# Half-quarter stores and loads of x, and logit products for eight chunks at a time out of twelve buffers

## What was changed

Every quarter of x is now stored and loaded in two halves of two tiles, with one semaphore for each half's store; the reload of a half is issued one store later. `xT` has twelve buffers instead of eight, and `product_x` takes eight chunks at a time, two for each 32 columns, in slots 3 and 7 instead of four chunks in slots 1, 3, 5 and 7. In the first part the products move accordingly, and ScalarE copies chunks 4 and 5 out before the sign of weight block 5 rather than after it. The work in products, transposes and bytes stays the same. The core of the diff:

```diff
-    XTB = 8
+    XTB = 12
+    GQ = 2 * CQ
+    G = C // GQ
-        GROUP = {1: 0, 3: 1, 5: 2, 7: 3}
+        GROUP = {3: 0, 7: 1}
+            def store_half(dst, par, q, h, tiles):
+                sp.dma_start(dst[:, tiles, q * QW:(q + 1) * QW],
+                             xb[:, par, tiles, q * QW:(q + 1) * QW]).then_inc(stored[par][q][h], 16)
+
+            def load_half(src, par, q, h):
+                sp.dma_start(xb[:, par, halves[h], q * QW:(q + 1) * QW],
+                             src[:, halves[h], q * QW:(q + 1) * QW]).then_inc(x_in[par][q], 16)
+            def refill(k, after, q, h):
+
+                sp.wait_ge(stored[k.par][q][h], k.half(16, 16))
+                load_half(after, k.par, q, h)
...
-                    sp.wait_ge(out_ok, k.at(UN, OSB + T * (q + 1)))
-                    sp.dma_start(here[:, :, q * QW:(q + 1) * QW],
-                                 xb[:, k.par, :, q * QW:(q + 1) * QW]).then_inc(stored[k.par][q], 16)
-                    if ahead2:
-
-                        sp.wait_ge(stored[k.par][q], k.half(16, 16))
-                        load_x(after, k.par, q)
+                    for h in range(2):
+                        sp.wait_ge(out_ok, k.at(UN, OSB + T * q + halves[h].stop))
+                        store_half(here, k.par, q, h, halves[h])
+
+                        if ahead2 and (q, h) != (0, 0):
+                            refill(k, after, *((q, 0) if h else (q - 1, 1)))
+                if ahead2:
+                    refill(k, after, Q - 1, 1)
...
-            def product_x(grp, par, ready):
-
-
-                pe.wait_ge(xT_ok, ready)
-                for jj in range(CQ):
-                    i = mm(psA[jj * CT:(jj + 1) * CT, :], bcur[:, par, grp * CQ + jj, :],
-                           xT[:, (grp * CQ + jj) % XTB].rearrange("p t n -> p (t n)"), start=(grp == 0), stop=(grp == Q - 1))
+            def product_x(e, grp):
+
+                pe.wait_ge(xT_ok, C * e + GQ * (grp + 1))
+                for c in range(GQ * grp, GQ * (grp + 1)):
+                    jj = c % CQ
+                    i = mm(psA[jj * CT:(jj + 1) * CT, :], bcur[:, e % 2, c, :],
+                           xT[:, (C * e + c) % XTB].rearrange("p t n -> p (t n)"), start=(c < CQ), stop=(c >= C - CQ))
                 i.then_inc(bx_done, 1)
```

More of the change, by code:

```diff
@@ L44, in adaln_ffn @@
     NPRE = 3
-    XTB = 8
-    assert CQ * CT == P and BW <= CT and XTB == 2 * CQ
+    XTB = 12
+    GQ = 2 * CQ
+    G = C // GQ
+    assert CQ * CT == P and BW <= CT and XTB == GQ + CQ
     assert RE == P and NA * R == P and H == O and Q * CQ == C and CQ == T == 4 and NB == 8
@@ L170, in adaln_ffn @@
         x_in = [[sem(f"x_in{i}_{q}") for q in range(Q)] for i in range(2)]
-        stored = [[sem(f"stored{i}_{q}") for q in range(Q - 1)] for i in range(2)]
-        stored_half = [[sem(f"stored{i}_last{h}") for h in range(2)] for i in range(2)]
+        stored = [[[sem(f"stored{i}_{q}_{h}") for h in range(2)] for q in range(Q)] for i in range(2)]
         osplit = sem("osplit")
@@ L297, in entry, with load_x @@
                 return dram[bass.ds(b, 1)].rearrange("b p t h -> (b p) t h")
-            def load_x(src, par, q, tiles=slice(0, T)):
-                sp.dma_start(xb[:, par, tiles, q * QW:(q + 1) * QW],
-                             src[:, tiles, q * QW:(q + 1) * QW]).then_inc(x_in[par][q], 16)
             halves = [slice(0, T // 2), slice(T // 2, T)]
-            def load_x_last(src, par):
-                for h in halves:
-                    load_x(src, par, Q - 1, h)
+            def store_half(dst, par, q, h, tiles):
[4 more added lines that the diff above has]
+                             src[:, halves[h], q * QW:(q + 1) * QW]).then_inc(x_in[par][q], 16)
+            def load_x(src, par, q):
+                for h in range(2):
+                    load_half(src, par, q, h)
             sp.dma_start(idrow[:], ids.rearrange("(a b) -> a b", a=1)).then_inc(ids_in, 16)
@@ L317, in _ @@
                     first = entry(x_v, 0)
-                if w in X_LOAD and X_LOAD[w] == Q - 1:
-                    load_x_last(first, 0)
-                elif w in X_LOAD:
+                if w in X_LOAD:
                     load_x(first, 0, X_LOAD[w])
@@ L337, in _ @@
             second = entry(x_v, 1)
-            for q in range(Q - 1):
+            for q in range(Q):
                 load_x(second, 1, q)
-            load_x_last(second, 1)
             def last_block(k, here, q):
                 for t in range(T):
-                    if q == Q - 1 or t == T - 1:
+                    if q == Q - 1 or t % 2 == 1:
                         sp.wait_ge(out_ok, k.at(UN, OSB + dve_tiles(T * q + t)))
                         sp.wait_ge(pool_out_ok, pool_tiles(T * q + t))
[L348 to L351, removed]
-                    sp.dma_start(here[:, :, q * QW:(q + 1) * QW],
-                                 xb[:, k.par, :, q * QW:(q + 1) * QW]).then_inc(stored[k.par][q], 16)
+                        store_half(here, k.par, q, t // 2, slice(t, t + 1) if q == Q - 1 else halves[t // 2])
+            def refill(k, after, q, h):
+                sp.wait_ge(stored[k.par][q][h], k.half(16, 16))
+                load_half(after, k.par, q, h)
             def body(k, ahead, ahead2):
@@ L362, in body @@
                         continue
[L363 to L367, removed]
-                        if ahead2:
[L369 to L372, removed]
-                    sp.wait_ge(out_ok, k.at(UN, OSB + T * (q + 1)))
-                    sp.dma_start(here[:, :, q * QW:(q + 1) * QW],
-                                 xb[:, k.par, :, q * QW:(q + 1) * QW]).then_inc(stored[k.par][q], 16)
-                    if ahead2:
-                        sp.wait_ge(stored[k.par][q], k.half(16, 16))
-                        load_x(after, k.par, q)
+                    for h in range(2):
+                        sp.wait_ge(out_ok, k.at(UN, OSB + T * q + halves[h].stop))
[4 more added lines that the diff above has]
+                    refill(k, after, Q - 1, 1)
             entries(body)
             for par in range(2):
[L383 to L387, removed]
+                for q in range(Q):
+                    for h in range(2):
+                        more = 1 if par == 1 and q == Q - 1 else 0
+                        sp.wait_ge(stored[par][q][h], 16 * (NB // 2 + more))
         @block.gpsimd
@@ L531, in g_high, with evac_x @@
                 nc.scalar.activation(g[:, par, 0, grp * CQ:(grp + 1) * CQ, :], gtmp[:, grp % 2], ACT.Copy).then_inc(ghigh_ok, 1)
[L533 to L537, removed]
+            def evac_x(e, u):
+                n = C * e + u
+                act.wait_ge(xtr_done, n + 1)
+                if n >= XTB:
+                    act.wait_ge(bx_done, (n - XTB) // GQ + 1)
+                nc.scalar.activation(xT[:, n % XTB], psT[:, u % 2, :].rearrange("p (t n) -> p t n", t=T), ACT.Copy).then_inc(xT_ok, 1)
             def evac_m(par, q, src=psM[:]):
@@ L566, in evac_x0 @@
                 for u in chunks:
-                    evac_x(u, u + 1, u // CQ - 1 if u >= XTB else None)
+                    evac_x(0, u)
             def first_high(n):
@@ L601, in _ @@
             first_high(3)
+            evac_x0(4, 5)
             sign_w(5)
-            evac_x0(4, 5)
             sign_w(6)
@@ L626, in _ @@
             sign_w(14)
-            evac_acc(Q)
+            evac_acc(G)
             sign_w(15)
@@ L630, in _ @@
             evac_m0(2)
-            evac_x(C, C + 1, Q)
-            evac_x(C + 1, C + 2, Q)
+            evac_x(1, 0)
+            evac_x(1, 1)
             nc.scalar.activation(scaled[0:1, 0, 0:1], ident[0:1, 0:1], ACT.Copy).then_inc(oscale_ok, 1)
@@ L637, in _ @@
             evac_m0(Q - 1)
-            for u in (C + 2, C + 3):
-                evac_x(u, u + 1, Q)
+            for u in (2, 3):
+                evac_x(1, u)
             def body(k, ahead, ahead2):
@@ L645, in body @@
                     if ahead and s == FOLD:
-                        evac_acc(k.at(Q, 2 * Q))
+                        evac_acc(k.at(G, 2 * G))
                     u = unit(FIRST, s, ahead, ahead2)
                     if u is not None:
-                        evac_x(u, k.at(C, C + u + 1), k.at(Q, Q + u // CQ - 1))
+                        evac_x(k.k + 1, u)
                     if ahead and s == PTR:
@@ L891, in transpose_x @@
                 if loaded is not None:
-                    pe.wait_ge(x_in[par][u // CQ], 2 * loaded if u // CQ == Q - 1 else loaded)
+                    pe.wait_ge(x_in[par][u // CQ], 2 * loaded)
                 if free is not None:
@@ L1022, in _ @@
             transpose_w(3)
-            pe.wait_ge(bcur_ok, 3)
-            product_x(0, 0, CQ)
             first_m(0)
@@ L1033, in _ @@
             first_m(3)
-            product_x(1, 0, 2 * CQ)
+            pe.wait_ge(bcur_ok, 3)
+            product_x(0, 0)
             transpose_w(7)
@@ L1042, in _ @@
             first_m(6)
-            product_x(2, 0, 3 * CQ)
```

(4 more changed lines are left out.)

## The computation

```python
Bx  = einsum('bnr <- bni,bri', x, B[ids])          # rank 16
h   = einsum('bno <- bnr,bor', Bx, A[ids])
routing   = softmax(h @ gate_w.T)                  # 8 experts
in_scale  = routing @ in_channel_scale
out_scale = routing @ out_channel_scale
y   = (h * in_scale) @ sign(weight).T * out_scale + bias
out = x + y
```

## Baseline

| what | value |
|---|---|
| median of 3 runs | 406.18 us (405.96 to 406.21) |
| profiled execution: its own time / span in the trace | 407.55 us / 405.7 us |
| TensorE matmuls busy | 377.5 us (93%) |
| GpSimd / ScalarE / VectorE busy | 249.4 / 213.1 / 211.7 us |
| granted TensorE clock, mean | 0.996 of full speed |
| HBM traffic over the span | 53.67 MB read, 33.55 MB written, 215 GB/s |
| share of the chain that ended last | TensorE 75%, DMA 14%, ScalarE 5% |

### One profiled run, no edit

The page is one execution under the profiler, slowest core; times in us unless marked ns, Lnnn a source line. Parts: engine busy times, 40 slices in busy tenths (PEclk is TensorE's granted clock), DMA queues, the critical chain, the costliest instruction groups (busy, mean ns, idle before and its releaser), DMA issues.

```text
span 405.7 us, 6217 instructions
## 1 busy us (share of the span) xinstructions
PE 377.5 (93%) x1998; PEld 198.3 (49%) x1998; DVE 211.7 (52%) x407; ACT 213.1 (53%) x356; POOL 249.4 (61%) x240
## 2 busy tenths in 40 slices
PE   1878899999989999999999999999999999999894
PEld 1745455655545445454545445455555455454341
DVE  4552234156942354356942354356942454456995
ACT  1667885466733334466843334466834234465552
POOL 3351015999999232299899332299899341299263
PEclk9999999999999999999999999999999999999998
DMA  8999996806766253457766263357766264453557
GB/s 263 412 410 411 411 416 214 312 22 238 259 209 209 103 209 112 146 164 244 269 208 208 105 207 116 145 172 242 263 214 206 101 207 132 158 173 135 184 209 259
DMA packets 39150, 87.99 MB, mean 217 GB/s; under 512 B 2874, under 2 KB 4026, under 8 KB 36794
## 3 DMA queue, kind: packets, MB, share of 16 engines
q1 hardware_dynamic: 39082, 87.40, 60.3%
q10 hardware_dynamic: 32, 0.13, 0.1%
HBM read 53.67 MB, written 33.55 MB: 215 GB/s over the span
## 4 chain that ended last, share of the span: by engine, by line
PE 75%; DMA 14%; ACT 5%; issue 2%; DVE 2%; ACTq 1%; SPq 0%; DVEq 0%
PE ps_pre L1112 22%; PE ps_m L919 21%; PE ps_x_T L896 12%; PE ps_p_T L905 7%; DMA x_rows<-in_L_ffn_weight_dram 7%; PE ps_oscale L1110 6%; DMA x_rows<-in_x_dram 3%; DMA out_dram<-x_rows 3%; PE ps_pre L919 3%; ACT scaled L563 2%; ACT scaled L659 2%; PE ps_p_T L913 2%; DMA x_T<-fn_in_channel_scale_dram 1%; DVE ps_pre L873 1%; PE ps_oscale L938 1%
## 5 line engine op out<-in xcount | busy, mean ns | idle before, releaser
L463 POOL TENSOR_TENSOR x_rows<-x_rows,bias_rows 128x512 f32<-128x512 f32 x128 | 158.0, 1274 | 10.9 <-DMA bias_rows<-in_L_ffn_bias_dram 10.9
L873 DVE TENSOR_TENSOR ps_pre<-ps_pre,scaled 128x512 f32<-128x512 f32 x120 | 83.6, 697 | 138.8 <-ACT scaled L659 105.7
L1112 PE MATMUL ps_pre<-m_rows,p_T 128*128 128x512 f32 x256 | 130.9, 592 | 0.4 <-DVE x_rows L864 0.4
L537 ACT ACTIVATE x_T<-ps_x_T 128x512 f32<-128x512 f32 x128 | 74.9, 597 | 97.2 <-PE ps_x_T L896 96.8
L919 PE MATMUL ps_m<-sign_w_T,g_parts 128*128 128x512 fp8e4 x448 | 103.9, 379 | 0.7 <-ACT scaled L659 0.7
L659 ACT ACTIVATE scaled<-ps_oscale 128x512 f32<-128x512 f32 x120 | 71.4, 595 | 36.5 <-PE ps_oscale L1110 36.4
L896 PEld LDWEIGHTS ps_x_T<-ident,x_rows 128*128 128x128 f32 x512 | 59.8, 140 | 57.3 <-issue 32.5
L864 DVE TENSOR_TENSOR x_rows<-ps_pre,x_rows 128x512 f32<-128x512 f32 x120 | 82.8, 690 | 3.2
L489 POOL TENSOR_TENSOR g_parts<-g_full,g_parts 128x512 f16<-128x512 f32 x24 | 27.8, 1159 | 86.7 <-ACT g_parts L531 86.7
L896 PE MATMUL ps_x_T<-ident,x_rows 128*128 128x128 f32 x512 | 76.1, 276 | 2.4 <-DMA x_rows<-in_x_dram 1.8
L919 PEld LDWEIGHTS ps_m<-sign_w_T,g_parts 128*128 128x128 f16 x448 | 42.6, 98 | 58.0 <-issue 14.2
(11 more groups left out here) (114 smaller groups left out, 178.4 us busy)
## 6 DMA issues: line engine op xcount, KB each, us to landing
x_rows<-in_x_dram SPq DMA_DIRECT2D x24, 1024.0 KB, 5.2
out_dram<-x_rows SPq DMA_DIRECT2D x24, 1024.0 KB, 4.2
x_rows<-in_L_ffn_weight_dram SPq DMA_DIRECT2D x16, 1024.0 KB, 12.1
x_rows<-in_x_dram SPq DMA_DIRECT2D x16, 512.0 KB, 4.9
out_dram<-x_rows SPq DMA_DIRECT2D x14, 512.0 KB, 6.3
a_cols<-in_L_cond_A_dram SPq DMA_DIRECT2D x1, 1024.0 KB, 6.7
m_rows<-in_L_cond_B_dram SPq DMA_DIRECT2D x1, 1024.0 KB, 10.6
bias_rows<-in_L_ffn_bias_dram SPq DMA_DIRECT2D x1, 1024.0 KB, 9.9
```

The costliest lines, as they stand in the source:

```text
L463: nc.gpsimd.tensor_tensor(xs, xs, biasb[:, q * QW:(q + 1) * QW], ALU.add).then_inc(xbias_ok, 1)
L537: nc.scalar.activation(xT[:, u % XTB], psT[:, u % 2, :].rearrange("p (t n) -> p t n", t=T), ACT.Copy).then_inc(xT_ok, 1)
L873: V.tensor_tensor(to, pre, by, ALU.mult).then_inc(mul_done, 1)
L1112: mm(psPre[:, bank(k, s)], pT[:, k.par, t, :], m[:, sl], start=True, stop=True).then_inc(pre_done, 1)
```

## Expected

TensorE was taken to set the time where the change acts. From 406.2 us, 3.5 (switches), 0.3 (first part) and 0.7 (halves) came off and 1.0 (ScalarE) went back: 402.7 us, between 400.0 and 405.8.

## On the chip

The kernel now needs 0.62% less time.

The changed kernel takes 403.67 us (403.31 to 404.93, six runs) against 406.18 us (405.96 to 406.44): a ratio of 0.9938, 95% interval 0.9923 to 0.9953. The two profiled executions are further apart, 405.7 against 401.8 us of span, because the profiled one of before took 407.55 us, 1.4 us above its kernel's median.

What follows compares the result with a forecast made beforehand.

Steps and rivals of the forecast that it cites:

- the price of a switch: Seven entries: joining groups saves two switches into and out of 32-column products each, 14 x 0.25 = 3.5 us.
- the halves as a small extra of 0.7 us: Stores and reloads of x: halves start stores earlier, cutting TensorE's 1.8 us of waits in two places; 0.7 us gain.
- 1.0 us given back to ScalarE: Slots 1 and 5, emptied of products: transposes follow faster and wait for ScalarE's evacuations; 1.0 us lost.
- The strongest rival of the prediction: Entries: emptied slots only wait for ScalarE, double group delays main products, 0.3 us lost each; about 408 us (slower: 0.10).
- 0.3 us won in the first part: First part: two more switches saved, perhaps one of them on the chain; 0.3 us gain.

## Afterwards

### Why the prediction was nearly right, and by which errors

**The main cause.** Joining the products into eights saves two switches into and out of the 32-column products in each of seven entries, about 0.5 us an entry, and storing and loading x in halves keeps that saving from turning into waits for x. Neither part wins alone: with only the eights the kernel took 408.48 us (ratio 1.0061, 1.0039 to 1.0083), with only the halves 405.85 us (0.9993, 0.9973 to 1.0014), with both 403.67 us against 406.18 us. The traces add up: the eights shorten the seven entries (from ScalarE's first to its last copy to `p_T`) by 3.6 us (302.5 us with halves alone, 299.0 us with both), while waits for x stretch the entries by 5.0 us when stores and loads go in whole quarters (304.0 against 299.0 us).

**Right: the price of a switch.** The prediction took 0.23 to 0.28 us for each and 3.5 us for fourteen. The two kernels with halves differ by 3.6 us over the seven entries, and with the eight products of slot 3 taken apart again, without leaving the slot, entries free of waits grew by 0.24 to 0.33 us and the kernel took 405.76 us (ratio 0.9978, 0.9961 to 0.9996). The price is visible twice in the chain: eight records take 0.99 us and sixteen 1.85 us, and the transposes behind either take 0.59 instead of 0.44 us. The timeline shows why the second eight records are cheap:

```profile
137.76 0.16 PEld L901 LDWEIGHTS ps_p_T<-x_T,bx_logit_weights_now 128*32 128x32 f32 x8 [0.42 <-issue]
137.76 1.92 PE L901 MATMUL ps_p_T<-x_T,bx_logit_weights_now 128*32 128x512 f32 x16
138.21 0.13 PEld L901 LDWEIGHTS ps_p_T<-x_T,bx_logit_weights_now 128*32 128x32 f32 x4 [0.30 <-issue]
138.64 0.13 PEld L901 LDWEIGHTS ps_p_T<-x_T,bx_logit_weights_now 128*32 128x32 f32 x4 [0.30 <-issue]
139.61 0.10 PEld L1104 LDWEIGHTS ps_oscale<-out_scale_stack,r_T 72*128 72x128 bf16 x1 [0.84 <-issue]
```

This is one double group of the changed kernel (start us, us, engine, line; in brackets the idle time before). Within the group the next weights are loaded while earlier columns still stream; the next load of full width waits 0.84 us, until the group is through. The Trainium skill states in "TensorEngine Tiling (Array Packing)", section Key Properties, that a change of tiling mode, unlike a change of tile, drains TensorE; this case agrees, at about a quarter of a microsecond for each pair of changes, while the sixteen records, which change tiles all along, take 1.85 us together, 0.12 us apiece.

**Wrong: the halves as a small extra of 0.7 us.** That term was read from the waits of the kernel before, 1.8 us in two places, as if it did not depend on the other term. But the loop of store and reload sets a floor for how soon an entry's chunks can be transposed. What the waits are for is the reload of the third quarter, finished near the end of an entry that keeps its adapter, where TensorE is quick; before, this loop was just too slow in two places. With the eights alone the waits of the transposes for x rose in the trace from 1.8 to 4.3 us and from two to three, and the chain passes through a store of 5.59 us and a load of 6.76 us, one after the other.

The saved switch is not all that tightened the loop. The products of slot 1 now stand in slot 3, behind the transposes that need this reload. The first line below is the changed kernel, the second the kernel before, both in an entry without such a wait; the third is the kernel with the eights alone in the same entry as the second (start us, us, engine, line; in brackets the idle time before):

```profile
118.77 0.60 PE L892 MATMUL ps_x_T<-ident,x_rows 128*128 128x128 f32 x4
301.45 0.62 PE L896 MATMUL ps_x_T<-ident,x_rows 128*128 128x128 f32 x4
302.08 0.66 PE L901 MATMUL ps_x_T<-ident,x_rows 128*128 128x128 f32 x4 [1.14 <-DMA x_rows<-in_x_dram]
```

ScalarE's copy to `p_T` starts at 108.75, 290.28 and 290.76 us in these entries. So the changed kernel's transposes come 10.0 us behind it where the kernel before needed 11.2 us, and with whole quarters the reload holds them to 11.3 us.

With halves, part of the reload goes while the rest is stored. In the changed kernel the two halves of that quarter go out for loading at 108.2 and 111.8 us, the first while the second half's store, issued at 107.7 us, is under way; with whole quarters the one load goes out at 113.0 us, behind a store issued at 107.2 us. The changed kernel's trace then shows no wait of a transpose for x, and 0.9 us ahead of weight loads. The margin is small: with slot 3 taken apart, halves and all, 0.8 us of such waits came back. So the term's worth is 5.0 us beside the eights in the traces (4.8 us between the medians of 408.48 and 403.67 us), and without them some 2 us in the trace and nothing clear of noise in the timed runs.

**Wrong: 1.0 us given back to ScalarE.** The emptied slots were to make transposes wait for ScalarE's copies of earlier chunks. Those waits, ahead of TensorE's weight loads, fell from 15.6 us in 19 waits to 3.9 us in 15. The strongest rival of the prediction, double groups that hold up the main products for a time of about 408 us, rested on the same step and did not come; that 408 us was measured with the eights alone has another cause, the waits for x.

**Wrong in sign: 0.3 us won in the first part.** One switch fewer on the chain was to win it. The first part, up to ScalarE's first copy to `p_T`, lost 1.9 us instead (75.5 to 77.4 us). Three traces with the new order reach that copy at 76.9 to 77.5 us and three with the old one at 75.3 to 75.5 us; with the old order put back in the changed kernel it stands at 75.5 us and the kernel at 402.3 us, 1.4 us less, with intervals that overlap (0.9886 to 0.9942 and 0.9923 to 0.9953). The prediction looked at the number of switches there and not at the order. How the order costs this time is seen in part. In the changed kernel ScalarE copies chunks 4 and 5 before it makes the sign of weight block 5, which then starts at 34.6 instead of 31.8 us, and TensorE turns weight block 6 at 38.3 instead of 36.5 us. It catches up some of this where it had waited 1.1 us for weight block 8 before and now does not. The rest shows in the chains, the changed kernel's first:

```profile
56.22 0.72 PE ps_oscale L934 x8
...
61.85 1.85 PE ps_p_T L901 x16
63.70 0.65 PE ps_oscale L934 x8
```

```profile
50.10 0.99 PE ps_p_T L905 x8
...
53.20 1.92 ACT scaled L563
55.12 0.05 issue
55.16 0.71 PE ps_oscale L938 x8
...
60.78 0.99 PE ps_p_T L905 x8
```

At 56.22 us, before at 55.16 us, TensorE had last waited for a weight block, 1.06 us later than before; from there to its wait for VectorE it has no gap and takes 0.86 us more, since sixteen records stand there and not eight. But the other eight were on the chain before, too, at 50.10 us, so moving them is not by itself a loss. Taking this group apart again brought the first copy to 76.22 us, and ScalarE's order put back alone to 76.75 us; in the timed runs neither stands out (403.52 and 403.31 us, each spread over 1.7 us or more). Which of the moves costs what stays open, and so does the part of the granted clock, which fell in every trace with the new order and in two of the three with the old one.

**Why the sum still held.** 402.7 us was forecast and 403.67 us measured. The switches were sized right; too little credit for the halves (0.7 against 2.1 us between the two traces) and a loss to ScalarE that did not come (1.0 us) stood against a first part that was 2.2 us worse than forecast. The forecast rested on a trace of before that was itself 1.4 us above its kernel's median, and the median fell by 2.5 us where the traces differ by 3.9 us. That the sum came so close is luck: its errors cancel, and it is no proof of its terms.

**What the size of transfers suggests.** The Trainium skill, "DMA: Bandwidth & Descriptors", section Bandwidth, advises to batch transfers to 1 MiB or more for at least 75% of peak bandwidth, by which halves of 512 KB should cost. Here there is something to the rule: a half load lands in 5.2 us in the median, no sooner than a whole quarter of 1,024 KB before, and for the same 87.40 MB the queue's packets took 66.0% of the DMA engines' time instead of 60.3%. The halves were no loss all the same (ratio 0.9993 alone): in the trace the reload of one half starts while the other half is still being stored.

### What to carry to other kernels

When two parts of a change act on one loop, price them together: an engine that gets faster needs its buffers back sooner, and a turnaround that just held before becomes the limit. Look for small waits on a buffer's reload before shortening what runs ahead of its use, or moving work out from there to behind it. And a count of switches saved does not price a new order: where the same change also reorders a stretch bound by several engines, forecast that stretch from its chain, and try it by itself.

### What the runs showed of the hardware that was not expected

TensorE's granted clock fell to one half (1.2 of 2.4 GHz) in the first 35 us in the profile of every kernel but the one before, at different times and for different lengths. In the changed kernel TensorE was busy for 0.79 us of the 2 us ahead of the fall (windows: stretch, length, TensorE's busy us (records), granted clock, DMA share, GB/s):

```profile
22.00:24.00 2.00, 0.79 (x7) 1.00 1.07 425
24.00:26.00 2.00, 1.08 (x8) 0.68 0.96 369
26.00:28.00 2.00, 1.35 (x4) 0.50 1.08 412
28.00:30.00 2.00, 2.00 (x6) 0.50 1.04 428
```

The first eight records of `product_m` took 3.59 us there against 1.90 us before, where the clock stayed at 1.00 although TensorE was busy for only 0.85 us between 24 and 26 us. Yet the lost time did not follow the dip: with halves alone the clock stood at 0.60 and 0.55 between 20 and 24 us and the first copy came at 75.26 us, earlier than before, where ScalarE later waited 2.17 us for a weight block's transfer (until 41.8 us), which can take up such a delay; with ScalarE's order put back the clock was at half from 20 to 32 us and the first copy at 76.75 us, earlier than with the shorter dip of the changed kernel. Nor is the kernel before shown to be spared: the mean granted clock of its other executions lay between 0.984 and 0.998, that of the profiled one was 0.996.
